# Four chained conv blocks on one core: conv2's weights spread once, conv3 and y1 in quarters of the array, the statistics' chain and the last hand-overs in another order

### Which function is being tuned?

```python
# layer 0: four groups, mask in blocks of 4x4 pixels
out = relu(gconv(x * m1, w1, 0))
out = relu(gconv(out * m2, w2, 1))
out = gconv(out * m2, w3, 0)
x = relu(out + x)
# layer 1
mu = mean(x); var = var(x)                     # over all channels and pixels
y = einsum('bchw,mc->bmhw', (x - mu) * rsqrt(var + EPS), W_down)
x = x + 0.3 * einsum('bmhw,mc->bchw', y, W_down)
# layer 2
t, p, g = Wt @ x, Wp @ x, Wg @ x
att = softmax(einsum('bpn,bpm->bnm', t, p))
x = batch_norm(Wz @ (g @ att.T)) * gamma + beta + x
# layer 3
t, p, g = Wt @ x, Wp @ x, Wg @ x
a = [sum(alpha_o * p**o * g) for o in (0, 1, 2)]
z = Wz @ sum(a[o] * alpha_o * t**o for o in (0, 1, 2))
x = (z - mean(z)) * rsqrt(var(z) + EPS) * gn_w + gn_b + x
```

### What does the change do?

- conv2's weights are spread over the block-diagonal tile once in fp32 (in the memory of v, which is free then); ScalarE rounds the spread tile to its high part and VectorE subtracts for the low part. Before, high and low were split first and both spread.
- conv1 runs in column halves into two banks, and VectorE starts on the first half when it is there. The product that adds x's first quarter to conv3 is cut in two, one half of it inside conv2; one filler matmul goes.
- conv3 uses four row quarters of the array (32 rows each) in place of two halves; y1 uses four column quarters (32 columns each), and leaves the sum over the two channel tiles to the next product.
- z's third piece goes from ScalarE to GpSimd, whose operation gets two steps in place of one. VectorE's small operations of the statistics and es and wds stand in another order, wds apart.
- In the last stage ScalarE makes a linear piece before a copy, TensorE does a second output product before the norm's average, the scaled weights come in two pieces, gn_b is made after the first output piece, and two stores are merged.

```diff
@@ -129,6 +127,7 @@
         v = sb("v", [P, KT, N])
+        w2bd = v[:, 0, 0:2 * TAP * P].rearrange("p (b x o) -> p b x o", b=2, x=TAP)
         t2_h = sb("t2_h", [P, N], f32r)
@@ -201,7 +200,7 @@
-        CONV1, CONV2, CONV3 = 0, 1, 2
+        CONV1, CONV2, CONV3 = (0, 7), 1, 2
         E_BANK, Y1_BANK, ZAVG_BANK = 6, 7, 6
@@ -286,8 +285,8 @@
         zc_done, lane_done, o_dve, o_act, out_done = (sem(s) for s in ("zc_done", "lane_done", "o_dve", "o_act", "out_done"))
-        Z_ORDER, ZA_ORDER, STATS_ORDER = (0, 2, 1, 3), (2, 1, 3), (0, 2, 3, 1)
-        ACT_Z, POOL_Z = (0, 3), (2, 1)
+        Z_ORDER, ZA_ORDER, STATS_ORDER = (0, 2, 1, 3), (2, 1, 3), (0, 2, 1, 3)
+        ACT_Z, POOL_Z = (0,), (2, 1, 3)
         Y3_PIECES = [qs(c) for c in range(4)]
@@ -335,14 +334,12 @@
             sp.dma_start(out[ms(0), qs(1)], o_sb[:, 0, qs(1)]).then_inc(out_done, 16)
-            sp.wait_ge(o_dve, 3)
-            sp.dma_start(out[ms(1), qs(0)], o_sb[:, 1, qs(0)]).then_inc(out_done, 16)
             sp.wait_ge(o_dve, 4)
-            sp.dma_start(out[ms(1), qs(1)], o_sb[:, 1, qs(1)]).then_inc(out_done, 16)
+            sp.dma_start(out[ms(1), hs(0)], o_sb[:, 1, hs(0)]).then_inc(out_done, 16)
             sp.wait_ge(o_dve, 5)
...
             sp.dma_start(out[ms(0), hs(1)], o_sb[:, 0, hs(1)]).then_inc(out_done, 16)
-            sp.wait_ge(out_done, 6 * 16)
+            sp.wait_ge(out_done, 5 * 16)
@@ -393,7 +389,7 @@
                 pool.wait_ge(za_done, 1 + ZA_ORDER.index(i))
-                nc.gpsimd.tensor_scalar(z[:, m, hs(h)], za[:, m, hs(h)], 0.0, None, ALU.max).then_inc(z_ready[i], 1)
+                nc.gpsimd.tensor_scalar(z[:, m, hs(h)], za[:, m, hs(h)], 1.0, 0.0, ALU.mult, ALU.max).then_inc(z_ready[i], 1)
@@ -456,7 +452,8 @@
             pool.wait_ge(wz3g_ready, 1)
-            nc.gpsimd.tensor_scalar(wz3s[:, :], wz3g[:, :], gn_rs[:, 0:1], 0.0, ALU.mult, ALU.add).then_inc(wz3s_ready, 1)
+            for m in range(KT):
+                nc.gpsimd.tensor_scalar(wz3s[:, ms(m)], wz3g[:, ms(m)], gn_rs[:, 0:1], 0.0, ALU.mult, ALU.add).then_inc(wz3s_ready, 1)
@@ -466,13 +463,15 @@
             act.wait_ge(pa_in, 16)
-            nc.scalar.copy(w2c_h[:, :], w2c).then_inc(w2ch_ready, 1)
             nc.scalar.copy(m_cols[:, :].rearrange("p (c r) -> p c r", r=REP),
...
                            ).then_inc(mask_ready, 1)
+            for b, blocks in enumerate((2, 3)):
+                act.wait_ge(w2bd_ready, blocks)
+                nc.scalar.copy(w2bd_h[:, b], w2bd[:, b]).then_inc(w2bdh_ready, 1)
@@ -486,6 +485,8 @@
             nc.scalar.copy(w3_h[:, :, :], w3t_sb[:, :, :]).then_inc(w3h_ready, 1)
+            act.wait_ge(pb_in, 16)
+            nc.scalar.mul(ew[:, GAIN_COLS], wd, L1_GAIN).then_inc(wdg_ready, 1)
@@ -502,7 +503,6 @@
             z_high(3)
-            nc.scalar.activation(z[:, 1, hs(1)], za[:, 1, hs(1)], ACT.Relu).then_inc(z_ready[3], 1)
@@ -514,7 +514,7 @@
-            act.wait_ge(y1_done, 2)
+            act.wait_ge(y1_done, 2 * KT)
             act.wait_ge(y1b_done, 1)
@@ -596,11 +596,11 @@
             tb = L3_BANKS[1][2]
-            act.wait_ge(t3_done, 2)
-            nc.scalar.copy(t3[:, qs(2)], ps[:, tb, qs(0)]).then_inc(t3_ready, 1)
             act.wait_ge(cf_done, 1)
...
             nc.scalar.activation(lin[:, qs(1)], t3[:, qs(1)], ACT.Identity, scale=cf[:, 1:2], bias=cf[:, 0:1]).then_inc(lin_act, 1)
+            act.wait_ge(t3_done, 2)
+            nc.scalar.copy(t3[:, qs(2)], ps[:, tb, qs(0)]).then_inc(t3_ready, 1)
             nc.scalar.activation(bank(T3Q[1]), bank(tb), ACT.Square).then_inc(t3q_ready, 1)
@@ -628,23 +628,24 @@
-            def expand(dst, src):
-                slots = as32(src).rearrange("p (s x o) -> p s x o", s=TAP, x=TAP)
+            def expand(src):
+                slots = src.rearrange("p (s x o) -> p s x o", s=TAP, x=TAP)
                 for b in range(2):
-                    yield nc.vector.tensor_tensor(
-                        dst[:, 0, :, rows(b)].rearrange("p x (g o) -> p x g o", g=G),
+                    nc.vector.tensor_tensor(
+                        w2bd[:, 0, :, rows(b)].rearrange("p x (g o) -> p x g o", g=G),
                         slots[:, b].unsqueeze(2).broadcast_to([P, TAP, G, OC]),
-                        bm4[:, :].unsqueeze(1).unsqueeze(3).broadcast_to([P, TAP, G, OC]), ALU.mult)
-                yield nc.vector.tensor_tensor(
-                    dst[:, 1].rearrange("p x (j o) -> p x j o", o=OC),
+                        bm4[:, :].unsqueeze(1).unsqueeze(3).broadcast_to([P, TAP, G, OC]), ALU.mult).then_inc(w2bd_ready, 1)
+                nc.vector.tensor_tensor(
+                    w2bd[:, 1].rearrange("p x (j o) -> p x j o", o=OC),
                     slots[:, 2].unsqueeze(2).broadcast_to([P, TAP, 2 * G, OC]),
-                    bm8s[:, :].unsqueeze(1).unsqueeze(3).broadcast_to([P, TAP, 2 * G, OC]), ALU.mult)
+                    bm8s[:, :].unsqueeze(1).unsqueeze(3).broadcast_to([P, TAP, 2 * G, OC]), ALU.mult).then_inc(w2bd_ready, 1)
...
             nc.vector.memset(zeros, 0.0).then_inc(zeros_ready, 1)
+            nc.vector.memset(wsum[:, :], 0.0).then_inc(wsum_ready, 1)
             dve.wait_ge(zeros_ready, 1)
@@ -658,30 +659,25 @@
             nc.vector.tensor_copy(w1v[MID:P, :, OC:2 * OC], w1c[MID:P]).then_inc(w1_ready, 1)
-            dve.wait_ge(w2ch_ready, 1)
             dve.wait_ge(bms_ready, 3)
-            high_blocks = expand(w2bd_h, w2c_h[:, :])
-            for _ in range(2):
-                next(high_blocks).then_inc(w2bdh_ready, 1)
-            low(w2c_l[:, :], w2c, w2c_h[:, :]).then_inc(w2cl_ready, 1)
-            dve.wait_ge(w2cl_ready, 1)
-            low_blocks = expand(w2bd_l, w2c_l[:, :])
-            for _ in range(2):
-                next(low_blocks).then_inc(w2bdl_ready, 1)
+            expand(w2c)
+            dve.wait_ge(w2bd_ready, 3)
+            dve.wait_ge(w2bdh_ready, 1)
+            low(w2bd_l[:, 0], w2bd[:, 0], w2bd_h[:, 0]).then_inc(w2bdl_ready, 1)
...
             dve.wait_ge(mask_ready, 1)
-            dve.wait_ge(conv1_done, 2)
             dve.wait_ge(pad_zero, 4)
...
             for n, r in enumerate(CONV2_ROWS):
-                nc.vector.tensor_tensor(c1m[:, r], bank(CONV1).rearrange("p (r c) -> p r c", c=SIDE)[:, r], m_rows[:, r],
+                dve.wait_ge(conv1_done, 2 * (n + 1))
+                nc.vector.tensor_tensor(c1m[:, r], bank(CONV1[n]).rearrange("p (r c) -> p r c", c=SIDE)[:, r], m_rows[:, r],
                                         ALU.mult).then_inc(c1m_done, 1)
...
                                                op0=ALU.max, op1=ALU.mult).then_inc(c1h_ready, 1)
-            next(high_blocks).then_inc(w2bdh_ready, 1)
-            next(low_blocks).then_inc(w2bdl_ready, 1)
+            dve.wait_ge(w2bdh_ready, 2)
+            low(w2bd_l[:, 1], w2bd[:, 1], w2bd_h[:, 1]).then_inc(w2bdl_ready, 1)
             nc.vector.scalar_tensor_tensor(out=c1, in0=c1m, scalar=0.0, in1=m_rows, op0=ALU.max, op1=ALU.mult).then_inc(c1_done, 1)
@@ -692,8 +688,10 @@
             dve.wait_ge(pb_in, 16)
-            nc.vector.reduce_sum(wsum[:, :], wd, axis=AX.X).then_inc(wsum_ready, 1)
-            nc.vector.tensor_scalar(ew[:, GAIN_COLS], wd, L1_GAIN, None, ALU.mult).then_inc(wdg_ready, 1)
+            dve.wait_ge(wsum_ready, 1)
+            for h in range(2):
+                q = quad(2 * h)
+                nc.vector.reduce_sum(wsum[q, :], wd[q, :], axis=AX.X).then_inc(wsum_ready, 1)
             dve.wait_ge(sel_ready, 1)
@@ -723,6 +721,7 @@
             nc.vector.bn_aggr(z_mv[:, 0:2], z_st[:, :, :].rearrange("p i s -> p (i s)")).then_inc(zmv_done, 1)
+            z_low(2)
             dve.wait_ge(zavg_done, 1)
@@ -730,23 +729,23 @@
             nc.vector.tensor_scalar(z_ve[:, :], z_nv[:, :], -1.0, L1_EPS, ALU.mult, ALU.add).then_inc(zve_done, 1)
-            dve.wait_ge(zrs_done, 1)
-            nc.vector.tensor_scalar(z_nm[:, :], z_gl[:, 0:1], z_rs[:, 0:1], -1.0, ALU.mult, ALU.mult).then_inc(znm_done, 1)
-            dve.wait_ge(znm_done, 1)
-            dve.wait_ge(wsum_ready, 1)
-            nc.vector.tensor_scalar(y1_b[:, :], wsum[:, :], z_nm[:, 0:1], None, ALU.mult).then_inc(y1b_done, 1)
-            z_low(2)
-            z_low(3)
+            dve.wait_ge(wsum_ready, 3)
+            nc.vector.tensor_scalar(z_nm[:, :], wsum[:, :], z_gl[:, 0:1], -1.0, ALU.mult, ALU.mult).then_inc(znm_done, 1)
             dve.wait_ge(selh_ready, 1)
...
             dve.wait_ge(ewlo_ready, 1)
-            nc.vector.scalar_tensor_tensor(out=ews[:, :], in0=as32(ew_h[:, :]), scalar=sel_h[:, 0:1], in1=ew_lo[:, :],
+            nc.vector.scalar_tensor_tensor(out=es, in0=as32(ew_h[:, 0:3 * PR]), scalar=sel_h[:, 0:1], in1=ew_lo[:, 0:3 * PR],
                                            op0=ALU.mult, op1=ALU.add).then_inc(ews_ready, 1)
+            dve.wait_ge(zrs_done, 1)
+            dve.wait_ge(znm_done, 1)
+            nc.vector.tensor_scalar(y1_b[:, :], z_nm[:, :], z_rs[:, 0:1], None, ALU.mult).then_inc(y1b_done, 1)
```

(72 more changed lines are left out.)

### What does the profiler show before the change?

How to read it: one execution, slowest core, us unless ns; L and a number is a source line. 1 busy time by engine, 2 the same in 40 slices (tenths; PEclk the granted TensorE clock), 3 DMA queues, 4 the chain that set the end, 5 groups by cost and what they waited for, 6 DMA issues and landing times.

```text
span 88.7 us, 1355 instructions
## 1 busy us (share of the span) xinstructions
PE 82.8 (93%) x454; PEld 63.0 (71%) x454; DVE 65.6 (74%) x152; ACT 49.4 (56%) x95; POOL 34.6 (39%) x51
## 2 busy tenths in 40 slices
PE   6989999999999999999999999999998999998920
PEld 2322857687487788889898999998965978565710
DVE  5977993894695974999386758886599997687730
ACT  4253250895266399996894949810026554571850
POOL 6902346598207005902969542900032015020400
PEclk9999999999999999999999999999999999999999
DMA  2899000000000000000000000000000000000075
GB/s 51 304 398 381 18 0 0 0 0 0 0 4 7 0 0 0 0 0 0 7 4 0 0 0 0 0 0 7 0 0 0 0 0 0 0 4 0 0 257 216
DMA packets 2278, 3.68 MB, mean 41 GB/s; under 512 B 224, under 2 KB 1632, under 8 KB 2272
## 3 DMA queue, kind: packets, MB, share of 16 engines
q1 hardware_dynamic: 1984, 3.18, 9.8%
q10 hardware_dynamic: 288, 0.42, 1.5%
HBM read 2.55 MB, written 1.05 MB: 41 GB/s over the span
## 4 chain that ended last, share of the span: by engine, by line
PE 78%; DVE 7%; DMA 5%; ACT 4%; issue 2%; DVEq 0%; ACTq 0%
PE ps L1125 13%; PE ps L1206 10%; PE ps L1092 9%; PE ps L1107 8%; PE ps L950 6%; DMA pa<-in_pack_a 5%; PE ps L1084 4%; PE ps L993 3%; PE ps L994 3%; PE ps L999 3%; PE ps L983 2%; PE ps L939 2%; PE ps L1041 2%; DVE bn_st L809 2%; PE ps L972 2%
## 5 line engine op out<-in xcount | busy, mean ns | idle before, releaser
L760 DVE TENSOR_REDUCE nmx<-ps 128x1 f32<-128x1024 f32 x8 | 9.8, 1222 | 5.3 <-PE ps L1092 5.2
L543 ACT CAST et_h<-ps 128x512 fp32r<-128x512 f32 x16 | 8.6, 589 | 3.5 <-PE ps L1107 2.9
L644 DVE TENSOR_TENSOR et_l<-ps,et_h 128x512 fp32r<-128x512 f32 x16 | 10.2, 681 | 0.4 <-ACT et_h L543 0.4
L537 ACT ACTIVATE ex<-ps,nmx 128x1024 f32<-128x1024 f32 x8 | 9.1, 1132 | 0.0
L1107 PE MATMUL ps<-ident,ex 128*128 128x128 f32 x64 | 8.4, 274 | 0.0
L931 PE MATMUL ps<-const-bfloat16-1.0 128*128 128x512 bf16 x22 | 7.4, 479 | 0.8 <-PEq L1315 0.8
L1107 PEld LDWEIGHTS ps<-ident,ex 128*128 128x128 f32 x64 | 7.3, 140 | 1.0 <-issue 0.2
L428 POOL TENSOR_TENSOR v<-x_sb,z 128x512 f32<-128x512 f32 x4 | 5.2, 1302 | 5.1 <-ACT x_sb L549 5.0
L1084 PE MATMUL ps<-p_h,t_h 128*128 128x512 f32 x16 | 6.6, 414 | 0.0
L1092 PE MATMUL ps<-p_h,t_l 128*128 128x512 f32 x16 | 6.4, 400 | 0.0
L1092 PE MATMUL ps<-p_l,t_h 128*128 128x512 f32 x16 | 6.3, 395 | 0.0
(11 more groups left out here) (216 smaller groups left out, 203.2 us busy)
## 6 DMA issues: line engine op xcount, KB each, us to landing
x_sb<-in_x SPq DMA_DIRECT2D x2, 512.0 KB, 4.5
out<-z SPq DMA_DIRECT2D x4, 128.0 KB, 2.0
w2t_sb<-in_w2t SPq DMA_DIRECT2D x1, 384.0 KB, 5.5
w3t_sb<-in_w3t SPq DMA_DIRECT2D x1, 384.0 KB, 5.8
wz_in_sb<-in_wz3t SPq DMA_DIRECT2D x1, 256.0 KB, 6.0
out<-z SPq DMA_DIRECT2D x1, 256.0 KB, 2.6
out<-z ACTq DMA_DIRECT2D x1, 256.0 KB, 2.8
pb<-in_pack_b SPq DMA_DIRECT2D x1, 164.0 KB, 4.9
```

Source lines behind the costliest of these rows:

```text
L537: nc.scalar.activation(ex[:, i % 2, :], pair(SCORE[i]), ACT.Exp, bias=nmx[:, i:i + 1], accum_out=rsum[:, i:i + 1]).then_inc(ex_done, 1)
L543: nc.scalar.copy(et_h[:, b * HT:(b + 1) * HT, ms(i)], bank(TRANS + b).rearrange("p (j n) -> p j n", j=HT)).then_inc(eth_ready, 1)
L644: return nc.vector.tensor_tensor(dst, src, as32(high), ALU.subtract)
L760: nc.vector.tensor_reduce(nmx[:, i:i + 1], pair(SCORE[i]), axis=AX.X, op=ALU.max, negate=True).then_inc(mx_done, 1)
```

### How fast was the old version?

| | us |
|---|---|
| median of 3 runs | 90.94 (90.78 to 91.03) |
| profiled execution | 90.49 |
| its span in the trace | 88.7 |
| TensorE busy | 82.8 (93%) |
| VectorE busy | 65.6 (74%) |
| ScalarE busy | 49.4 (56%) |
| GpSimd busy | 34.6 (39%) |
| granted TensorE clock | 1.0 over the span |

### What did the forecast say?

The prediction took TensorE, busy for 93% of the span, to bound the kernel. From 90.94 us it took 1.7 for earlier gain products, added 0.3 for weight loads and took 0.3 at the end: 89.2 us, between 88.6 and 90.2.

### Did it help?

The kernel now needs 3.1% more time.

The changed kernel takes 93.56 us (93.29 to 94.80, 4 runs) against 90.86 us of the kernel before in the same runs: ratio 1.031, 95% interval 1.0277 to 1.0342. It is slower by 2.7 us where 1.7 less was forecast.

What follows compares the result with a forecast made beforehand.

Steps and rivals of the forecast that it cites:

- GpSimd's two-operation form is well under 1502 ns: GpSimd's z pieces: with a third piece added, the two-operation form was expected well under the present form's 1502 ns each.
- a slow third piece: z's third piece on GpSimd: if slow, a smaller gain, near 90 us; called likelier than the slower case, no separate chance.
- The statistics start 0.25 us earlier and the gain products near 25.4 us, 1.7 earlier: VectorE's statistics move only some 0.25 us; gain products start near 25.4 us instead of 27.09, from 2.0 of shorter matmuls.
- Quarters of the array save 1.0 us in conv3 and 0.9 in y1: TensorE before the scores: conv3 at 1.96 us saves about 1.0, y1 at 1.87 saves 0.9, both replacing pairs by quarters.
- strongest way to the other side: conv3 and y1: quarters run one after another, adding 1.96 + 1.87 us, time about 94.5; held unlikely, slower overall 0.04.
- The last stage gains 0.3 us: End of the kernel: new orders fill VectorE's 0.24 us and TensorE's 0.42 us waits; with merged stores, 0.3 us gained.

### Why was the prediction wrong?

The main cause of the 2.7 us is the third piece of z, moved from ScalarE to GpSimd and made there by an operation of two steps (multiply, max). ScalarE made it in 0.62 us beside GpSimd's two; on GpSimd three pieces follow each other at 1.93 us each, the last is ready at 21.9 us, and VectorE's statistics, the scale of y1, the gain products (y1 times two small matrices, es and wds) and the scores wait for it. The kernel before with only this edit took 93.16 us (2.35 more than its 90.81). The changed kernel with only this edit taken back took 91.05 us in the median in place of 93.56, and 89.50 in one of ten executions.

**"GpSimd's two-operation form is well under 1502 ns": wrong, and the step that failed.** On it rested that the third piece costs nothing: the sum has no term for it and lets the statistics move with their start. The form measured 1928 ns, 426 more than max alone, and TensorE waited 2.75 us ahead of the sums of the statistics. The trace before had a row for max alone and none for multiply with max, so nothing stood behind "well under". Putting back the form alone gave 92.45 us, so 1.1 us is the form; the larger part is the place, the third piece behind the other two. Even at the measured 1502 ns the sum could have been made: GpSimd starts when the first sum is there, near 16.2 us, three times 1.5 us end at 20.7, the last statistics operation adds 0.69, and the statistics end about 1.0 us later than before. Measured with the form put back they end at 21.52 us against 20.42 before. The prediction named a slow third piece as a reason for a smaller gain, near 90 us, and didn't carry it through to y1, where it makes the kernel slower.

**"The statistics start 0.25 us earlier and the gain products near 25.4 us, 1.7 earlier": the first right, the second a third too large, even without the third piece.** With the piece on ScalarE, GpSimd's first piece starts at 16.24 us in place of 16.48 and the statistics are brought together at 20.22 in place of 20.46, both 0.24 earlier. The gain products start at 25.79 us in place of 26.93 in the same view, 1.1 earlier. The shorter conv3 doesn't arrive in full: TensorE now waits 0.24 us for the statistics, and the products that sum them start only 0.45 us earlier (20.86 in place of 21.31); the rest is y1. With the piece on GpSimd the gain products start at 29.68 us.

**Quarters of the array save 1.0 us in conv3 and 0.9 in y1: right for y1, conv3 a little less.** conv3 fell from 1.96 to 1.16 us (0.8 saved), y1 from 1.94 to 1.06 us at full clock (0.9 saved, with the third piece on ScalarE). The "strongest way to the other side", quarters that run one after another, did not happen: the time came out slower, and by another way. The Trainium skill, TensorEngine Tiling (Array Packing), § Theoretical Speedup, gives up to four times for a side of 32 and up to two for 64. The step from pairs to quarters here is 1.7 and 1.8 times, within that.

**Left out of the prediction: VectorE's operation on wds meets GpSimd's low part of w3.** In its new place, behind the y1 copies, the operation on wds starts within 0.05 us of GpSimd's subtraction for w3. In the changed kernel it then takes 2.17 us (0.48 without the meeting) and holds up the low parts of the projections that the scores need. With the third piece back and this meeting removed by one later wait on GpSimd the kernel took 89.51 us, 1.54 less than most executions with only the third piece back. No trace shows one of those slower executions. The rule behind it is in the Trainium skill, SBUF — State Buffer, § Who interferes with whom: a VectorE instruction with two SBUF inputs contends with a GpSimd instruction that reads SBUF, over a shared port that one of them holds alone. The trace agrees: the loser takes about the sum of both (0.48 + 1.84 = 2.32 against 2.17 measured).

**Left out too: the clock.** TensorE's gap of 2.75 us and y1 in quarters are followed by a granted clock of 0.5, that is 1.2 GHz, from about 24.5 to 28 us. It isn't the main cause: with the gap filled by twelve products the clock stayed at 1.0 and the kernel took 93.65 us, since VectorE's operation on wds held the scores until the same moment. With only w3's low part later one execution took 93.49 us and the other three about 95, with more time at half clock; why is open. Both edits together gave 92.26 us. So half clock and meeting hide behind each other and are worth 1.3 us together. That and the 2.75 us of the third piece are the distance of 4.05 us from 89.51 to 93.56.

**The last stage gains 0.3 us: right in kind, about 0.2 reach the end.** From the coefficients to ScalarE's last output operations the distance fell from 7.39 to 7.06 us; to the end of the span it fell from 11.95 to 11.77.

The forecast of 89.2 us is near the 89.51 us that the change gives without its two faults (the third piece on GpSimd and the meeting with w3), but part of that nearness is luck: the kernel before took 90.64 us in the runs beside it, so the gain is 1.1 us where 1.7 was forecast.

### What carries over to other kernels?

- An operation moved to an engine that already has a row of such operations costs its own time there behind the others, not beside them: add up the queue of that engine and ask who waits for its last one. A price for one form of an operation (max) is no price for another (multiply, max) on GpSimd.
- When VectorE's operations are put in a new order, look at what GpSimd runs at the new moment: two operations whose inputs lie in SBUF can take the sum of both, and a later wait on the engine that isn't in a hurry (here GpSimd, idle for 3.3 us ahead of it) removes it.
- Where two delays hide each other, taking away one alone says "nothing". Only taking away both shows what they cost.

### What did the runs show of the hardware that wasn't expected?

- GpSimd on 128x512 fp32: max alone 1502 ns, multiply then max 1928 ns, multiply-add 695 ns. On 128x1024, twice the elements, its multiply-add takes 1128 ns. The Trainium skill, GPSIMD Engine Reference, § 4.1 Engine selection, calls one-input work roughly line-rate; the forms with max take 2.2 and 2.8 times the multiply-add of the same size, and the measurement decides.
- Who loses the meeting isn't seen from the recorded start. wds starts 0.04 to 0.05 us ahead of GpSimd both where it loses (28.88 and 28.92 us, 2.17 us long) and where it wins (26.39 and 26.44 us, 0.48 us long). That one kernel does either from execution to execution is what its times suggest (one of ten at 89.50 us, nine at 90.82 to 91.51); only the first kind has a trace.
- How long TensorE idles doesn't alone decide whether its clock falls. In the kernel before with the third piece on GpSimd, after a gap of 2.12 us and y1 in pairs (1.94 us), the clock stayed at 1.0 in the profiled execution. In the changed kernel with GpSimd's one-step form, after a gap of 1.44 us and y1 in quarters (1.26 us), the granted clock was 0.5 (1.2 GHz) from about 23.7 to 27 us and the products took 0.63 us. Why is left open.
